# Zero fills of a scratch matrix on another engine's queue, in shorter packets, and break rows in three loads

## The edit

ScalarE issues the twenty fills of "attn" on its own DMA queue, one at the end of each slot from slot -3 on (its pipeline starts with three slots of filling), each once the fill four before has landed; four counters follow them. Every fill, also the six that SyncE still issues in "begin", is written in four pieces a partition, so that a packet's run is a quarter as long. ScalarE's loop has its first five turns written out instead of one, SyncE's three instead of five. The breaks come in loads of 8, 32 and 64 slots, the second behind the loads of slot 3, the third behind those of slot 8. GpSimd waits for the fills themselves, and begins its scatters two parts at a time, four slots earlier than before.

```diff
             sp.dma_start(group_bases[:], d.group_bases).then_inc(loaded, 16)
             sp.wait_ge(zeroed, 2)
             sp.dma_start(d.brk[EP:EP + 1].rearrange("(p r) -> p r", p=1), end[:]).then_inc(kept, 16)
-            fill_unit(sp, d, c, 0)
-            fill_unit(sp, d, c, 1)
+            fill_unit(sp, d, c, 0, 2)
+            fill_unit(sp, d, c, 1, 2)
             sp.wait_ge(brk_ready, 1)
             sp.dma_start(d.brk[0:EP].rearrange("(p c) -> p c", p=P), brk[:]).then_inc(kept, 16)
             sp.wait_ge(key_ready, 1)
...
                     sp.dma_start(table[q * Q * P:(q + 1) * Q * P, :].rearrange("(t p) f -> p t f", p=P),
                                  rows[q % 2][:, :, a:z]).then_inc(stored[q % 2], 16)
                 if q + 2 < FIRST_FILLS:
-                    fill_unit(sp, d, c, q + 2)
+                    fill_unit(sp, d, c, q + 2, 2)
             sp.wait_ge(loaded, LOADS + 16)
             sp.wait_ge(kept, 16 * 3)
             for b in two:
...
             chain(nc.vector.tensor_copy(c.need[:], need_f[:]))
 
 
-def fill_unit(sp, d, c, n):
-
-
-
-
-    if n >= 2:
-        sp.wait_ge(c.fill_done[n % 2], 16 * (n // 2))
-        sp.sem_inc(c.filled, 1)
-    if n == 0:
-        sp.dma_start(d.A[NC * NC:TRASH].rearrange("(p r) -> p r", p=NG), c.zeros[0:NG, :]).then_inc(c.fill_done[0], 16)
-    else:
-        rows = d.A[(n - 1) * (P * NC):n * (P * NC)].rearrange("(p r) -> p r", p=P)
-        sp.dma_start(rows, c.zeros[:]).then_inc(c.fill_done[n % 2], 16)
+FILL_RING, FILL_PARTS = 4, 4
+
+
+def fill_unit(engine, d, c, n, in_flight):
+
+    if n >= in_flight:
+        before = n - in_flight
+        engine.wait_ge(c.fill_done[before % FILL_RING], 16 * (before // FILL_RING + 1))
+    first, size = (NC * NC, NG) if n == 0 else ((n - 1) * (P * NC), P)
+    rows = d.A[first:first + size * NC].rearrange("(k p r) -> p k r", k=FILL_PARTS, p=size)
+    engine.dma_start(rows, c.zeros[0:size, :].rearrange("p (k r) -> p k r", k=FILL_PARTS)).then_inc(
+        c.fill_done[n % FILL_RING], 16)
+
+
+def wait_filled(engine, c, units):
+
+    for n in range(units - FILL_RING, units):
+        engine.wait_ge(c.fill_done[n % FILL_RING], 16 * (n // FILL_RING + 1))
 
 
 U = 32
...
             dve.wait_ge(applied, QUADS)
 
 
-def pipeline(engine, slot, ahead, behind=0):
+def pipeline(engine, slot, ahead, behind=0, first=1):
 
 
 
 
 
     assert behind <= RING
-    first = 1
     last = (NG - ahead) // RING
     for g in range(-ahead, first * RING):
         slot(g // RING, g % RING)
...
 
 def scattered_by(slot):
 
-
-
-
-    late = FILLS - FIRST_FILLS + 1
+    if slot < 1:
+        return 0
+    late = FILLS - FIRST_FILLS - 2
     if slot <= late:
-        return 2 * ((slot + RING - 1) // RING)
-    begun = 2 * ((late + RING - 1) // RING)
+        return 2 * ((slot + 2 * RING - 1) // RING)
+    begun = 2 * ((late + 2 * RING - 1) // RING)
     return begun + (2 * BESIDE_GATHERS - begun) * (slot - late) // (NG - 1 - late)
 
 
...
                 "same_ready", "chosen", "added", "targets", "sums"))
         ready = [s.sem(f"ready{b}") for b in ring]
         gathered = [s.sem(f"gathered{b}") for b in ring]
-        brk_in = [s.sem(f"brk_in{k}") for k in two]
+        brk_in = [s.sem(f"brk_in{k}") for k in range(3)]
         (passed, began, gapped, awayed, picked, flipped, evacuated, expanded, multiplied, scored, turned, ran, topped,
          risen, rested, lowered, decayed, masked, exped, returned, copied, probs, messages, summed,
          done) = (s.sem(n) for n in (
...
              "turned", "ran", "topped", "risen", "rested", "lowered", "decayed", "masked", "exped", "returned",
              "copied", "probs", "messages", "summed", "done"))
         joined, asked, given, chained, fetched = (s.sem(n) for n in ("joined", "asked", "given", "chained", "fetched"))
-        EARLY = 8
+        BREAKS = [0, 8, 40, T]
+        AHEAD = 3
         STARTS = 3 + (2 if dots else 0) + (2 if scatter else 0)
         pattern = "p t (d h) -> p t d h" if dots else "p t (h d) -> p t h d"
         block = s.block()
...
 
             used = expanded if dots else turned
             base_regs = [sp.alloc_register(f"{name}_base{t}") for t in streams]
-            def load_breaks(part, a, z):
+            def load_breaks(part):
+                a, z = BREAKS[part] * P + (1 if part else 0), BREAKS[part + 1] * P + 1
                 for t in streams:
                     sp.dma_start(brk[t * R:(t + 1) * R, a:z], bc(d.brk[t * T * P + a:t * T * P + z], 0, R)).then_inc(
                         brk_in[part], 16)
 
-            load_breaks(0, 0, EARLY * P + 1)
-            unrolled = -(-(FILLS - FIRST_FILLS) // RING) if scatter else 1
-            for turn in range(unrolled):
+            load_breaks(0)
+            for turn in range(3):
                 for b in ring:
                     load(turn, b)
-                    if turn * RING + b == 2:
-                        load_breaks(1, EARLY * P + 1, T * P + 1)
-                    if scatter and FIRST_FILLS + turn * RING + b < FILLS:
-                        fill_unit(sp, d, c, FIRST_FILLS + turn * RING + b)
-            if scatter:
-                for n in (FILLS, FILLS + 1):
-                    sp.wait_ge(c.fill_done[n % 2], 16 * (n // 2))
-                    sp.sem_inc(c.filled, 1)
-            with sp.Fori(unrolled, NG // RING) as turn:
+                    if (turn, b) in ((0, 3), (2, 0)):
+                        load_breaks(1 + turn // 2)
+            with sp.Fori(3, NG // RING) as turn:
                 for b in ring:
                     load(turn, b)
 
         @block.gpsimd
         def _(pool):
-            AHEAD = 3
             issued = 0
             for g in range(-AHEAD, NG):
                 ahead, b = g + AHEAD, (g + AHEAD) % RING
...
                 while scatter and issued < scattered_by(g):
                     part, half = issued // 2, issued % 2
                     if half == 0:
-                        pool.wait_ge(c.filled, min(1 + (part + 1) * G, FILLS))
+                        wait_filled(pool, c, min(1 + (part + 1) * G, FILLS))
                         pool.wait_ge(targets, part + 1)
                         pool.wait_ge(sums, part + 1)
                     scatter_half(pool, d, c, part, half)
...
 
             def gap(turn, b):
 
-                if isinstance(turn, int) and turn * RING + b == 0:
-                    act.wait_ge(brk_in[0], S * 16)
-                elif not (isinstance(turn, int) and (turn * RING + b + 1) * P < EARLY * P + 1):
-                    act.wait_ge(brk_in[1], S * 16)
+                for part in range(3):
+                    if not isinstance(turn, int) and part or isinstance(turn, int) and (
+                            BREAKS[part] <= turn * RING + b < BREAKS[part + 1]):
+                        act.wait_ge(brk_in[part], S * 16)
                 if at_least(turn, b, 2):
                     wait(topped, turn, b, -1)
                 nc.scalar.copy(gaps[b % 2][:], brk[:, bass.ds((turn * RING + b) * P, P + 1)]).then_inc(gapped, 1)
...
                 for k, stage in order:
                     if stage and inside(*later(turn, b, k)):
                         stage(*later(turn, b, k))
-
-            pipeline(act, slot, 3)
+                if scatter and isinstance(turn, int) and FIRST_FILLS + AHEAD + turn * RING + b < FILLS:
+                    fill_unit(act, d, c, FIRST_FILLS + AHEAD + turn * RING + b, FILL_RING)
+
+            pipeline(act, slot, AHEAD, first=-(-(FILLS - FIRST_FILLS - AHEAD) // RING) if scatter else 1)
             act.wait_ge(asked, 1)
             nc.scalar.activation(factor[:], ref[:], ACT.Exp).then_inc(given, 1)
 
...
             c.to, c.add = matrix.sb("to", [P, NG * G], I32), matrix.sb("add", [P, NG * G])
             c.scattered = [matrix.sem(f"scattered{b}") for b in range(RING)]
             c.landed = matrix.sem("landed")
-            c.fill_done = [matrix.sem(f"fill_done{b}") for b in range(2)]
-            c.filled = matrix.sem("filled")
+            c.fill_done = [matrix.sem(f"fill_done{b}") for b in range(FILL_RING)]
             with Stage(nc, "fill") as filling:
                 c.zeros = filling.sb("zeros", [P, NC])
                 begin(nc, d, c)
```

## The program it belongs to

```python
score = einsum('edh,edh->eh', q[rows], k[cols])          # layer 0, 8 heads
p = exp(score - segment_max(score, rows)[rows])
out = segment_sum((p / denom[rows])[:, None, :] * v[cols], rows)
...
h = (1 - ALPHA) * segment_sum(w[:, None] * h[col], row) + ALPHA * x   # layer 1, ten times
...
x = _layernorm(x + layer(x))
```

## Where the time went without the edit

| what | us |
|---|---|
| time, median of 3 runs | 3804.24 (3803.2 to 3807.39) |
| the profiled execution's own time | 3804.5 |
| its span | 3802.6 |
| VectorE busy over the span | 1988.6 |
| ScalarE busy over the span | 1129.9 |
| GpSimd busy over the span | 1715.0 |
| VectorE waiting for rows of keys, 40 to 125 us | 33.0 in 4 waits |

### One profiled run, no edit

One profiled execution on the slowest core, in us unless ns is written; L12 is line 12 of the kernel. 1 busy time (PEld: TensorE's weight loads), 2 busy tenths in 40 slices (PEclk: granted clock), 3 DMA queues, 4 the chain that ended last, 5 costly groups with the idle time before them and its releaser, 6 DMA issues. The chain is left out here.

```text
span 3802.6 us, 65111 instructions
## 1 busy us (share of the span) xinstructions
PE 3129.1 (82%) x17339; PEld 2171.8 (57%) x17339; DVE 1988.6 (52%) x6084; ACT 1129.9 (30%) x3628; POOL 1715.0 (45%) x1715
## 2 busy tenths in 40 slices
PE   4577777777769699999999999976778764999997
PEld 2466666666555355555555555544555553888887
DVE  5789999999930000000000000027999975777776
ACT  2333433333310000000000000037888854333333
POOL 3457777777667100000000000026777752777774
PEclk8666666666679799999999999987877876999999
DMA  8964444434238575585566558534333322455553
GB/s 295 352 212 117 115 117 115 120 113 121 67 136 280 185 290 188 196 296 192 196 241 245 188 197 295 193 114 100 76 76 77 76 49 84 135 139 138 138 138 103
DMA packets 279319, 618.44 MB, mean 163 GB/s; under 512 B 111517, under 2 KB 196307, under 8 KB 250880
## 3 DMA queue, kind: packets, MB, share of 16 engines
q1 hardware_dynamic: 195920, 448.75, 34.4%
q0 software_dynamic: 80480, 166.61, 16.4%
q10 hardware_dynamic: 2848, 2.29, 0.2%
HBM read 557.59 MB, written 59.88 MB: 162 GB/s over the span
## 5 line engine op out<-in xcount | busy, mean ns | idle before, releaser
L1491 PE MATMUL prop_p_h<-prop_ring,all_acc 128*128 128x448 f32 (+1 forms) x2520 | 954.1, 539 | 10.5 <-DMA prop_ring<-scratch_A 10.5
L1491 PEld LDWEIGHTS prop_p_h<-prop_ring,all_acc 128*128 128x128 f32 x2520 | 476.5, 190 | 469.2 <-issue 458.0
L1540 DVE SCALAR_TENSOR_TENSOR all_acc<-prop_p_h,all_acc 128x448 f32<-128x448 f32 (+1 forms) x70 | 43.5, 622 | 1168.0 <-PE prop_p_h L1491 1163.2
L1704 PE MATMUL tp_p_sum<-tp_pick,tp_msg 128*128 128x128 f32 x4160 | 491.6, 278 | 68.8 <-DVE tp_msg L1659 68.8
L378 POOL COPY fin_w_row<-all_ident 128x128 f32<-128x128 f32 x1 | 0.3, 287 | 1213.0 <-POOLq L66 1213.0
L949 POOL DMA_INDIRECT attn_gat<-scratch_kv_rows,all_index x416 | 413.5, 994 | 256.2 <-issue 170.2
L1704 PEld LDWEIGHTS tp_p_sum<-tp_pick,tp_msg 128*128 128x128 f32 x4160 | 474.1, 193 | 86.7 <-issue 74.3
L1608 POOL DMA_INDIRECT tp_gat<-scratch_tp_rows,all_index x416 | 419.2, 1008 | 143.7 <-issue 103.3
L809 POOL DMA_INDIRECT scratch_A<-matrix_add,matrix_to x416 | 407.7, 980 | 154.8 <-issue 118.2
L949 POOL DMA_INDIRECT gat_gat<-scratch_xw_rows,all_index x416 | 406.5, 977 | 147.8 <-issue 127.2
L1570 ACT COPY all_acc<-prop_p_t 128x512 f32<-128x512 f32 (+1 forms) x70 | 37.8, 540 | 1359.3 <-PE prop_p_t L1467 1359.3
(11 more groups left out here) (251 smaller groups left out, 4931.1 us busy)
## 6 DMA issues: line engine op xcount, KB each, us to landing
prop_ring<-scratch_A SPq DMA_DIRECT2D x180, 1600.0 KB, 8.1
scratch_A<-fill_zeros SPq DMA_DIRECT2D x25, 1600.0 KB
attn_win<-scratch_q_rows SPq DMA_DIRECT2D x416, 64.0 KB
attn_key_row<-scratch_key SPq DMA_DIRECT2D x104, 256.0 KB
prop_kept<-scratch_A SPq DMA_DIRECT2D x8, 1600.0 KB, 16.9
attn_gat<-scratch_kv_rows,all_index POOLq DMA_INDIRECT x416
scratch_A<-matrix_add,matrix_to POOLq DMA_INDIRECT x416
gat_gat<-scratch_xw_rows,all_index POOLq DMA_INDIRECT x416
```

Of the source, the lines that this page charges most:

```text
L1491: last = nc.tensor.matmul(p_chunk[n], h[:, k, :], rows[:, a:z], start=k == 0, stop=ends)
L1540: nc.vector.scalar_tensor_tensor(ht[:, a:z], p_chunk[n], 1.0 - ALPHA, x01[:, a:z], ALU.mult, ALU.add).then_inc(evacuated, 1)
L1704: last = nc.tensor.matmul(p_sum[b % 2][:, t, :], msg[b % 2][:, t, k, :], pick[b][:, t, :], start=k == 0, stop=k == 4)
```

## On the chip

Run time stayed within half a per cent, down by 0.47%.

The changed kernel takes 3786.95 us (median of 5 runs, 3785.19 to 3788.68) against 3804.24 us before. The ratio is 0.9953, with a 95% interval of 0.9941 to 0.9965: 17.3 us less.

What follows compares the result with a forecast made beforehand. The prediction took DMA to bound the kernel at the head of attention, until about 120 us. 3804 less 20 us of waits plus 5 us for ScalarE's fills gave about 3789 us, 3776 to 3804 in 8 of 10.

Steps and rivals of the forecast that it cites:

- The place of the loss: At the head of attention, VectorE waits 3.91, 4.63 and 15.40 us for key rows; some 20 of 23.9 us should go.
- What makes the loss: On SyncE's queue, key rows come behind zero fills and the long second break load; four window loads take 20.12 us.
- ScalarE's cost: In attention, issuing fills inside ScalarE's slots adds 0.3 us a slot, some 5 us over the twenty.
- The sum: For the whole kernel, 3804 - 20 + 5 is about 3789 us, with a chance of 0.75 for faster.
- just begin earlier: The stages after attention keep their pace and only start sooner; no size of their own was given.
- The way to the other side: In attention, ScalarE stalls on queue or fill, GpSimd holds back gathers: 30 us for 20 gained, 3814 us; slower 0.12.

## Review

### Why the prediction was right in the time and wrong in a share of the cause

The main cause of the 17.3 us is the break load: one number per edge, which SyncE loads for many slots (groups of 512 edges) at a time. Before, 96 slots of breaks (four DMAs of 768 KB each) went onto SyncE's queue ahead of the windows and keys of slot 3, and VectorE stood 15.40 us for those keys. SyncE's queue before, start and length of the issue:

```profile
86.31 1.95 SPq L918 DMA_DIRECT2D attn_brk<-scratch_brk  x4
...
91.96 0.62 SPq L912 DMA_DIRECT2D attn_key_row<-scratch_key  x1
```

The keys of slot 3 were issued at 91.96 us and VectorE began on them at 119.66 us; after the change it was 87.40 and 100.07 us, with no wait. The break load itself took 19.4 us from issue to landing (median of its four DMAs). Cut into 32 and 64 slots, behind slots 3 and 8, with ScalarE's first five turns written out and everything else as before, the kernel took 3786.92 us, ratio 0.9954: the whole gain. The written-out turns alone are not the gain: the changed kernel with them, and with the breaks loaded as before, took 3806.9 us.

- **The place of the loss: right.** The prediction found it in three waits for rows of keys, 23.94 us, and expected some 20 us back. 22.8 us of these waits went, the keys of slot 3 were begun on 19.6 us earlier, and attention ended 21.6 us earlier.
- **What makes the loss: wrong in part, and this is the step that failed.** It named the zero fills on the queue, their long packets and the long break load together, the fills first and none with a share. With the fills on ScalarE's queue in short packets but the breaks loaded as before, the kernel took 3806.9 us (ratio 1.0012), and the wait at slot 3 was still 14.88 us. The fills' queue is worth the 3.91 us wait at slot 1 and 0.85 us at slot 2, and none of it showed in the time. Packets of the old length left 3789.31 us (0.9967). The prediction also named the group of four window loads that took 20.12 us to issue; those are slot 4's, issued behind the keys of slot 3, and so were held up too and did not hold these keys. The Trainium skill, "DMA: Bandwidth & Descriptors", section "Issuing engines are not separate DMA queues", says that starting DMAs from several engines saves only the time of issuing them, since all run on the same DMA engines. The run with the fills moved and the breaks as before agrees in its time, ratio 1.0012.
- **ScalarE's cost: not told apart.** 0.3 us a slot, 5 us in all, were counted for issuing fills. The price came from a store in four pieces a partition that took 1.30 us to issue (of the table of keys and values; the prediction calls it the embedding), but the seven such stores, all alike, took 0.51 to 1.39 us. A fill's issue took 0.37 us, beside the arithmetic, and ScalarE never waited for an earlier fill. While fills run a slot takes 9.49 us (155.20 to 231.15 us, eight slots), before 9.56 us (165.61 to 232.52 us, seven): against the kernel before nothing is lost. But the change also wrote out ScalarE's turns, so that this is not the price of the fills alone. The kernel before with its breaks cut took 9.71 us a slot with ScalarE's loop (157.27 to 234.95 us) and 9.16 us with the turns written out (155.78 to 229.05 us). Against the latter the change is 0.33 us a slot slower, about what was counted; with long packets it took 9.50 us, so the packets are not the reason. Whether it is ScalarE's issuing, the four fills in flight, the earlier scatters or fills that run on longer (to 244.3 us, there to 214.1) was not tried. Counted from the first load of breaks, the change is 3.2 us ahead of that kernel at slot 9 and 0.5 us at slot 17: what it won over it at the head was lost again in the slots behind.
- **The sum: near by luck in part.** It had 15 us for attention, 20 won and 5 lost, and the later stages were to "just begin earlier". Attention won 21.6 us net, 6.6 more, and only 17.4 reach the end of the span. The gain is 19.8 us at the end of the sparse products, 19.0 at the last messages of the third layer, 18.3 at the last sums of the fourth. In the eight profiled kernels, what follows attention took from 2760.2 to 2767.1 us (2760.8 before, 2765.0 after), and the two ends of that range are both kernels that were slower than before; so the 4.2 us may be scatter between executions. It wasn't settled. That the later stages stay as they were was wrong in any case: the change also alters the third layer (below).
- **The way to the other side: half of it happened and did no harm.** A slower kernel was to come from ScalarE standing still at a full queue or an unfinished fill, and from GpSimd holding back gathers while it waits for fills. ScalarE never waited for the fill four before its own to land. GpSimd did wait for fills, 15.8 us in three waits, the longest 12.4 us; the gathers run three slots ahead, and VectorE waited 0.4 us for one.
- **What was overlooked:** the written-out turns of ScalarE, taken as a by-product of the fills, are a condition of the break split. A loop can't tell which slot it is in and waits for all parts of the breaks. With the breaks in three parts and ScalarE's loop begun after one turn, the kernel took 3812.35 us; ScalarE stood 21.67 us at the loop's first slot.

**The same happens in the changed kernel, in the third layer.** That layer runs the same code, so its breaks come in three parts too, but its ScalarE loop still begins after one turn. ScalarE's timeline after, at the first slot of that loop:

```profile
2583.39 0.30 ACT L1033 CAST gat_gaps<-gat_brk 128x129 f32 x1 [8.85 <-issue]
```

The view names no releaser; the code waits there for the last part, issued at 2568.86 us. All five kernels with three parts have this wait (8.19 to 8.85 us), the three with two parts don't. Counted from the end of the sparse products, VectorE begins the messages of the third layer's slot 4 after 91.8 us, against 98.8 us in the kernel before, and those of slot 5 after 104.3 us against 104.1. (At slot 4 the five kernels have 90.6 to 92.2 us and the three have 98.8 to 100.8.) So 7.0 us are won at the head there too and lost again at this wait. Writing out the turns in that layer was not tried; some 7 us is an estimate from these rows of what it could bring.

Moving the load alone is not enough: with the 96-slot load left whole but put behind slot 3, the wait moved to slot 4 (10.81 us) and the kernel took 3802.35 us, ratio 0.9995. Whether the cut alone would do, with the second part left behind slot 2, was not tried; nor was the whole load on another engine's queue.

### What to carry to other kernels

A bulk load that is needed late but issued early, on the queue of small urgent loads, can hold up the first of these: here 3.1 MB made VectorE wait 15.40 us for the next keys. Cut it to what the next slots need, and issue each part behind loads that have slack. Putting it one place later without cutting it only moved the wait by one slot here. When such a load is cut, look at the waits inside loops, in every stage that shares the code: a wait that can't know its iteration waits for the last part, and may cost more than the cut gains.

### What the runs showed of the hardware

A fill of 512 pieces took as long to issue from ScalarE (0.37 us) as one of 128 pieces from SyncE before (0.36 us, median of 25), and ScalarE's next activation began 0.11 us after the start of the issue. Stores of one shape took 0.51 to 1.39 us to issue on SyncE's queue. The break load of 3.1 MB held the next keys back alike with the fills on the same queue and with the fills on ScalarE's (15.40 and 14.88 us).
